# Expert slots: six of eight column blocks turned by DMA transposes of 16-bit planes, two by TensorE

### Which function is being tuned?

```python
xn = _layernorm(x)                                    # 6250 nodes x 256, f32
x = x + gnn(xn, edges) + mix(xn)                      # two SAGE layers on 100000 edges; linear attention and MLP
xf = _layernorm(x)
H = gelu(xf @ W1 + b1)                                # 256 -> 1024
probs = softmax(H @ Wg + bg)                          # 8 experts
assign = argmax(probs)
out = x + probs[assign] * (H @ Wd[assign] + bd[assign])
```

### What was edited?

Six of the eight 128-column blocks of `H` (`NW` = 768 columns) are stored in `hx_d` as two planes of 16-bit words, the low words and the high words of the f32 values; ScalarE makes the planes in a second pass over the tile. After a slot's gather, SyncE issues one DMA transpose of the 128 x 1536 words into `TP` (two buffers); VectorE copies the turned low words and ScalarE the turned high words into every second 16-bit place of `HT`, which gives the f32 values. TensorE turns the last two blocks, and ScalarE alone copies them. The eight logits are stored in the node's row (`HROW` grows from 1280 to 1288 values); each slot computes its softmax probability from them, and the gathers of probabilities, the table `prob_d` and the exponentials over `LG` ahead of the slots are gone. All first eight gathers are issued in a row.

```diff
-HROW = HID + C
+HROW = HID + C + NE
+ND = 6
+NW = ND * P
+STH = 32
...
+        planes = mbuf[:, HID:HID + NW].bitcast(U16).rearrange("p (k h) -> p k h", k=2)
+        TP = Gf[:, OB_SLOTS * C:OB_SLOTS * C + 2 * NW].bitcast(U16).rearrange("p (b k j t) -> p b k j t", b=2, k=2, j=ND)
+        HTw = [a[:, 0:ND, :].rearrange("p j t -> p (j t)").bitcast(U16).rearrange("p (j t k) -> p j t k", j=ND, k=2) for a in (HT, HT2)]
...
+            for i in range(SLOTS):
+                u, b = i % RB_SLOTS, i % 2
+                e.wait_ge(d_rb[u], i // RB_SLOTS * 16 + 16 + RB_BASE[u])
+                AT.wait(e, "e0", i, 2)
+                VT.wait(e, "e1", i, 2)
+                e.dma_start_transpose(TP[:, b].rearrange("p k j t -> p (k j) t"), RBw[:, u, 0:2 * NW]).then_inc(d_tp[b], 16)
...
 
             def gather_h(i):
                 u = i % RB_SLOTS
-                e.indirect_dma_start(RB[:, u, :], None, hx_d, bass.IndirectOffsetOnAxis(ap=node_g[:, i:i + 1], axis=0)
+                e.indirect_dma_start(RBw[:, u, :], None, hx_d, bass.IndirectOffsetOnAxis(ap=node_g[:, i:i + 1], axis=0)
                                      ).then_inc(d_rb[u], 16)
 
             def scatter(i):
...
-            def gather_p(i):
-                e.indirect_dma_start(prob_s[:, i:i + 1], None, prob_d, bass.IndirectOffsetOnAxis(ap=pidx[:, i:i + 1], axis=0)
-                                     ).then_inc(d_pr[i % RB_SLOTS], 16)
-            def evacuate(i, u):
-                PT.wait(e, "t1", i)
+            def low_words(i, u, turn):
+                e.wait_ge(d_tp[u % 2], turn * (RB_SLOTS // 2 * 16) + (u // 2 * 16 + 16 + TP_BASE[u % 2]))
                 PY.wait(e, "y", i, 2)
-                VT.done(e.tensor_copy((HT, HT2)[u % 2][:, HJ // 2:, :].rearrange("p j t -> p (j t)"), (B5, B7)[u % 2][:]), "e1")
-
-            def result(i, u, turn, round_):
+                VT.done(e.tensor_copy(HTw[u % 2][:, :, :, 0], TP[:, u % 2, 0]), "e1")
+
+            def negative_max(i, u):
+                if not isinstance(i, int) or i > 1:
+                    VS.wait(e, "sum", i, 2)
+                VN.done(e.tensor_reduce(sm[:, u % 2, 0:1], RB[:, u, HID + C:HROW], AX.X, ALU.max, negate=True), "max")
+
+            def probability(i, u):
+                AE.wait(e, "exp", i)
+                VS.done(e.tensor_reduce(sm[:, u % 2, 1:2], sm[:, u % 2, 2:2 + NE], AX.X, ALU.add), "sum")
+                VS.wait(e, "sum", i)
+                VS.done(e.reciprocal(prob_s[:, bass.ds(i, 1)], sm[:, u % 2, 1:2]), "prob")
+
+            def result(i, u, turn):
+                probability(i, u)
                 PY.wait(e, "y", i)
-                e.wait_ge(d_pr[u], round_ * 16 + (16 + PR_BASE[u]))
+                VS.wait(e, "prob", i)
                 if turn is not None:
                     e.wait_ge(d_out[u % OB_SLOTS], turn)
                     hold(e)
                 VO.done(e.scalar_tensor_tensor(o_sb[:, u % OB_SLOTS, :], (B6, FT)[u % 2][:, 0:C],
-                                               prob_s[:, bass.ds(i, 1)], RB[:, u, HID:HROW], ALU.mult, ALU.add), "o")
+                                               prob_s[:, bass.ds(i, 1)], RB[:, u, HID:HID + C], ALU.mult, ALU.add), "o")
...
                 def hid(t):
                     PQ2.wait(e, "t1", t, 1)
-                    e.wait_ge(d_sth, t * 16 + OPENED)
+                    e.wait_ge(d_sth, t * STH + OPENED)
                     for b in range(2):
                         PG2.wait(e, f"h{b}", t)
                         AG2.done(e.activation(Hb[:, b * 512:b * 512 + 512], pb[4 + b][:], ACT.Gelu), f"g{b}")
                     AG2.wait(e, "g1", t)
-                    e.dma_start(hx_d[rows(t), 0:HID], Hb).then_inc(d_sth, 16)
+                    AG2.done(e.activation(planes, Hb[:, 0:NW].bitcast(U16).rearrange("p (h k) -> p k h", k=2), ACT.Copy), "pl")
+                    e.dma_start(hx_d[rows(t), 2 * NW:2 * HID], Hb[:, NW:HID].bitcast(U16)).then_inc(d_sth, 16)
+                    AG2.wait(e, "pl", t)
+                    e.dma_start(hx_d[rows(t), 0:2 * NW], planes.rearrange("p k h -> p (k h)")).then_inc(d_sth, 16)
 
                 def store(t):
                     VX2.wait(e, "x2", t)
                     if t > 0:
                         e.wait_ge(d_store2, 16 * t)
-                    e.dma_start(hx_d[rows(t), HID:HROW], res[:, bass.ds(t, 1), :].rearrange("p a c -> p (a c)")
+                    e.dma_start(hx_d[rows(t), 2 * HID:2 * (HID + C)], res[:, bass.ds(t, 1), :].rearrange("p a c -> p (a c)").bitcast(U16)
                                 ).then_inc(d_store2, 16)
+
+                def store_logits(t):
+                    VL2.wait(e, "lg", t)
+                    e.dma_start(hx_d[rows(t), 2 * (HID + C):2 * HROW], LG[:, t, :].bitcast(U16)).then_inc(d_lgst, 16)
...
-            e.wait_ge(s_lmax, 1)
-            e.activation(LG[:], LG[:], ACT.Exp).then_inc(a_rt, 1)
-            e.wait_ge(s_prob, PROB_BASE + 1)
-            e.dma_start(prob_d.rearrange("(p t) o -> p (t o)", t=TILES), prob[:]).then_inc(d_prob, 16)
-
-            for first, jj in turns(e, SLOTS // 2):
-                for u in range(2):
-                    i = jj * 2 + u
+
+            def exponents(i, u):
+                VN.wait(e, "max", i)
+                AE.done(e.activation(sm[:, u % 2, 2:2 + NE], RB[:, u, HID + C:HROW], ACT.Exp, bias=sm[:, u % 2, 0:1]), "exp")
+
+            for first, jj in turns(e, SLOTS // RB_SLOTS):
+                for u in range(RB_SLOTS):
+                    i = jj * RB_SLOTS + u
+                    if not (first and u == 0):
+                        exponents(i - 1, (u - 1) % RB_SLOTS)
                     PT.wait(e, "t0", i)
                     PY.wait(e, "y", i, 2)
-                    AT.done(e.activation((HT, HT2)[u][:, 0:HJ // 2, :].rearrange("p j t -> p (j t)"), (B4, FO)[u][:], ACT.Copy), "e0")
+                    e.activation((HT, HT2)[u % 2][:, ND:, :].rearrange("p j t -> p (j t)"), (B4, FO)[u % 2][:, 0:HID - NW], ACT.Copy)
+                    e.wait_ge(d_tp[u % 2], jj * (RB_SLOTS // 2 * 16) + (u // 2 * 16 + 16 + TP_BASE[u % 2]))
+                    AT.done(e.activation(HTw[u % 2][:, :, :, 1], TP[:, u % 2, 1], ACT.Copy), "e0")
+            exponents(SLOTS - 1, RB_SLOTS - 1)
 
 
         @block.tensor
@@ -1849,12 +1870,10 @@
             e.wait_ge(s_et, 1)
             def slotT(i, u, turn):
                 e.wait_ge(d_rb[u], turn * 16 + (16 + RB_BASE[u]))
-                for b in range(2):
-                    (AT, VT)[b].wait(e, ("e0", "e1")[b], i, 2)
-                    for q in range(4):
-                        ins = e.transpose(((B4, B5), (FO, B7))[u % 2][b][:, q * P:(q + 1) * P],
-                                          RB[:, u, (b * 4 + q) * P:(b * 4 + q + 1) * P], ident[:])
-                    PT.done(ins, f"t{b}")
+                AT.wait(e, "e0", i, 2)
+                for q in range(HJ - ND):
+                    ins = e.transpose((B4, FO)[u % 2][:, q * P:(q + 1) * P], RB[:, u, NW + q * P:NW + (q + 1) * P], ident[:])
+                PT.done(ins, "t0")
...
                 for j in range(HJ):
                     if j == 0:
                         AT.wait(e, "e0", i)
-                    elif j == HJ // 2:
                         VT.wait(e, "e1", i)
```

More of the change, by code:

```diff
@@ L19 @@
 import concourse.mybir as mybir
-F32, F16, BF16, I32 = mybir.dt.float32, mybir.dt.float16, mybir.dt.bfloat16, mybir.dt.int32
+F32, F16, BF16, I32, U16 = mybir.dt.float32, mybir.dt.float16, mybir.dt.bfloat16, mybir.dt.int32, mybir.dt.uint16
 ALU, ACT, AX = mybir.AluOpType, mybir.ActivationFunctionType, mybir.AxisListType
@@ L191, in build @@
         ck_d = dram("ck_d", [2 * P])
-        hx_d = dram("hx_d", [TILES * P, HROW])
-        prob_d = dram("prob_d", [P * TILES, 1])
+        hx_d = dram("hx_d", [TILES * P, 2 * HROW], U16)
         res = sb("res", [P, TILES, C])
@@ L335, in build @@
         etf, et = sb("etf", [1, SLOTS]), sb("et", [1, SLOTS], I32)
-        prob = sb("prob", [P, TILES])
+        sm = sb("sm", [P, 2, 2 + NE])
         Sf = S.rearrange("p a b c -> p (a b c)").bitcast(F32)
@@ L352, in build @@
         prob_s, place = sb("prob_s", [P, SLOTS]), sb("place", [P, SLOTS])
-        pidx, pint = hT.rearrange("p h t -> p (h t)")[:, 0:SLOTS].bitcast(I32), hT.rearrange("p h t -> p (h t)")[:, 64:64 + SLOTS].bitcast(I32)
         RB = res.rearrange("p a c -> p (a c)")[:, 0:RB_SLOTS * HROW].rearrange("p (t c) -> p t c", c=HROW)
+        RBw = res.rearrange("p a c -> p (a c)")[:, 0:RB_SLOTS * HROW].bitcast(U16).rearrange("p (t c) -> p t c", c=2 * HROW)
         o_sb = Gf[:, 0:OB_SLOTS * C].rearrange("p (t c) -> p t c", c=C)
+        planes = mbuf[:, HID:HID + NW].bitcast(U16).rearrange("p (k h) -> p k h", k=2)
+        TP = Gf[:, OB_SLOTS * C:OB_SLOTS * C + 2 * NW].bitcast(U16).rearrange("p (b k j t) -> p b k j t", b=2, k=2, j=ND)
+        HTw = [a[:, 0:ND, :].rearrange("p j t -> p (j t)").bitcast(U16).rearrange("p (j t k) -> p j t k", j=ND, k=2) for a in (HT, HT2)]
```

(61 more changed lines are left out.)

### What does the profiler show before the change?

How to read it: one execution, slowest core, us unless ns; L and a number is a source line. 1 busy time by engine, 2 the same in 40 slices (tenths; PEclk the granted TensorE clock), 3 DMA queues, 4 the chain that set the end, 5 groups by cost and what they waited for, 6 DMA issues and landing times.

```text
span 2377.5 us, 54521 instructions
## 1 busy us (share of the span) xinstructions
PE 1899.3 (80%) x9541; PEld 1171.1 (49%) x9542; DVE 1154.7 (49%) x3216; ACT 545.1 (23%) x1242; POOL 1683.3 (71%) x1781
## 2 busy tenths in 40 slices
PE   3799999888788888786899999987665553679998
PEld 2356555554455555552455555444332221358887
DVE  8545554434577777774655455553332221442222
ACT  6434444333222222221122222221110000101111
POOL 6777777777777777757777777777777777256663
PEclk9999999999789998897999999998876665779999
DMA  7444444444444444434454545554444343375552
GB/s 218 137 131 131 134 131 127 129 127 123 136 141 140 138 135 142 140 102 140 150 164 153 163 153 162 153 154 137 133 131 121 117 121 108 111 245 179 165 164 72
DMA packets 168270, 336.21 MB, mean 141 GB/s; under 512 B 43125, under 2 KB 102999, under 8 KB 168117
## 3 DMA queue, kind: packets, MB, share of 16 engines
q0 software_dynamic: 86560, 245.35, 35.7%
q10 hardware_dynamic: 42774, 58.38, 7.2%
q1 hardware_dynamic: 38786, 31.12, 4.4%
HBM read 274.01 MB, written 58.75 MB: 140 GB/s over the span
## 4 chain that ended last, share of the span: by engine, by line
PE 41%; POOL 20%; issue 15%; DVE 14%; DVEq 4%; DMA 2%; ACT 1%; POOLq 1%; SPq 1%; ACTq 1%
POOL big L774 20%; PE bank L593 14%; PE bank L1867 8%; PE bank L1632 8%; PE bank L1855 2%; PE bank L1638 2%; PE bank L1790 2%; DVEq L527 1%; PE bank L1662 1%; PE bank L1657 1%; DVE m_s L1105 1%; DVE res L1135 1%; DVE bank L1099 1%; DVE lnt L1107 1%; DMA big<-hh_d,edges 1%
## 5 line engine op out<-in xcount | busy, mean ns | idle before, releaser
L774 POOL DMA_INDIRECT big<-xh_d,edges x771 | 737.5, 957 | 240.4 <-issue 227.8
L774 POOL DMA_INDIRECT big<-hh_d,edges x771 | 731.7, 949 | 242.7 <-issue 227.1
L1632 PE MATMUL bank<-big,S 128*128 x1960 | 583.9, 424 | 228.1 <-SPq L645 190.4
L977 DVE SCALAR_TENSOR_TENSOR S<-edges,tv,bank 128x512 f16<-128x512 f32 x490 | 365.4, 747 | 440.7 <-PE bank L1632 256.7
L1632 PEld LDWEIGHTS bank<-big,S 128*128 128x128 f16 x1960 | 203.1, 104 | 513.3 <-issue 371.1
L1630 PE MATMUL bank<-ones,S 128*128 128x1 f16 x980 | 166.4, 170 | 74.0 <-DVE S L977 42.9
L593 PE MATMUL bank<-turned,x1T 128*128 128x512 f32 x392 | 194.9, 619 | 0.0
L1630 PEld LDWEIGHTS bank<-ones,S 128*128 128x128 f16 x980 | 96.2, 98 | 87.7 <-issue 45.6
L1556 ACT ACTIVATE x1T<-bank 128x256 f32<-128x256 f32 x49 | 18.8, 383 | 505.9 <-PE bank L1638 499.7
L1353 DVE SCALAR_TENSOR_TENSOR big<-bank,prob_s,res 128x256 f32<-128x256 f32 x56 | 27.1, 484 | 183.0 <-PE bank L1869 183.0
L783 POOL DMA_INDIRECT res<-hx_d,node_g x56 | 54.1, 967 | 77.0 <-DVEq L1325 58.9
(11 more groups left out here) (242 smaller groups left out, 2896.8 us busy)
## 6 DMA issues: line engine op xcount, KB each, us to landing
hx_d<-mbuf ACTq DMA_DIRECT2D x49, 512.0 KB
big<-xh_d,edges POOLq DMA_INDIRECT x771
big<-hh_d,edges POOLq DMA_INDIRECT x771
st<-xh_d SPq DMA_DIRECT2D x768, 1.0 KB
ik<-hh_d SPq DMA_DIRECT2D x768, 1.0 KB
ik<-xh_d SPq DMA_DIRECT2D x640, 1.0 KB
st<-hh_d SPq DMA_DIRECT2D x640, 1.0 KB
big<-in_fwd_dram SPq DMA_DIRECT2D x8, 1024.0 KB, 11.8
```

The source lines that it names most:

```text
L774: e.indirect_dma_start(GS[layer][:, r, n % SC, :], None, table, bass.IndirectOffsetOnAxis(ap=srcx[:, n:n + 1], axis=0)).then_inc(d_g[r], 16)
L977: VI.done(e.scalar_tensor_tensor(S[:, walk.u, :, :], dst[:, bass.ds(c * SC, SC)].unsqueeze(2).to_broadcast([P, SC, P]), tv[:, bass.ds(k, 1 ...
L1632: ins = e.matmul(AGG[:], S[:, walk.u, j, :], GS[layer][:, bass.ds(slot, 1), j, :].rearrange("p a c -> p (a c)"), start=False, stop=False, ...
```

### What were the times without the change?

| | value |
|---|---|
| time of the kernel (median of the runs) and span of the profiled execution | 2378.32 us, 2377.5 us |
| TensorE (PE) busy over the span | 1899.3 us, 80% |
| GpSimd (POOL) busy over the span | 1683.3 us, 71% |
| L774, gathers of the second layer: busy, mean of one | 731.7 us, 949 ns |
| the same, idle before them, of that for nothing the profile shows | 242.7 us, 227.1 us |
| L1867, products of the slots, the two HT buffers | 102.4 us and 101.4 us busy |
| L1570, ScalarE gelu in the second layer, mean of one | 597 ns |
| ScalarE busy over the span | 545.1 us, 23% |
| DMA queue of indirect gathers and scatters (q0) | 245.35 MB, 35.7% of 16 engines |

### What was expected?

TensorE was taken to set the pace in the 56 end slots, with the DMA deciding whether the gain holds. 43 + 1 - 5 = 39 us off gave near 2340 us; predicted 2342 us, range 2330 to 2425 us.

### Did it help?

The kernel now needs 1.9% more time.

The changed kernel takes 2423.41 us (median of four runs, 2417.17 to 2430.72) against 2377.39 us for the one before beside it (four runs, 2375.8 to 2378.65): ratio 1.0192, 95% interval 1.0178 to 1.0205. It is 46 us slower. The profiled execution is the fastest of the four, with a span of 2415.4 us.

What follows compares the result with a forecast made beforehand.

Steps and rivals of the forecast that it cites:

- What TensorE would give back: In the 56 end slots, six of eight transposes leave TensorE: 0.77 us a slot, step 4.69 to 3.92, 43 us off.
- What the other parts cost: Second-layer ScalarE pass, about 1.5 us a tile, hides; slot copies, 1.3 us ScalarE and 1.5 us VectorE, fit under products.
- the 1 us that I expected from dropping the steps of the probabilities: Ahead of the slots, dropping the probability steps saves about 1 us.
- the forecast sum of 2340: Whole kernel: 43 + 1 - 5 = 39 us off, near 2340 us.
- At the same rate per byte a transpose would add 1.25 us, which makes 3.4 us of a step of 3.92: it fits: DMA engines in the slots: 2.1 us busy per step at 142 GB/s, plus 1.25 us per transpose, stays under the step.
- The start: First slot waits for its gather (6.27 us), then transpose and copies: about 5 us more than before.
- The way to slower that the prediction named: In the slots, small-piece transposes cost 5.5 us each, step grows 0.8 us, kernel 2428 us; chance of slower overall 0.38.

### Why was the prediction wrong?

The main cause of the 46 us is the DMA transposes beside the slots' gathers, in the same DMA engines. With the transposes left out and all the rest of the change kept, the kernel took 2338.8 us; with the transposes kept and the gathers from slot 8 on cut to 32 bytes a row, 2358.3 us; with both, 2423.4 us. The first two are single runs, but the differences are several times the spread of the change's runs (2417 to 2431 us).

- **What TensorE would give back: mechanism right, size a little off.** I took 0.77 us a slot, a step of 3.92 us in place of 4.69. Without the transposes in the DMA the step was 4.04 us; the two transposes left on TensorE take 0.37 us and not a quarter of 1.02. The 55 steps from the first product to the last fell from 257.9 to 223.6 us, 34 us less, where 43 were forecast for 56 slots.
- **What the other parts cost: right.** The second pass of ScalarE in the second layer (1.48 us a tile; forecast 1.5) hides: the first slot's gather is issued at 2097.72 us against 2097.73 before. So the 1 us that I expected from dropping the steps of the probabilities doesn't show either. The copies (1.07 us on ScalarE and 0.62 on VectorE; forecast 1.3 and 1.5) and the softmax in the slots hide too: without the transposes TensorE was busy throughout from 2115 to 2290 us. That this kernel's 2338.8 us lie by the forecast sum of 2340 is in part luck: the sum has 5 us for the transposes' start, which this kernel doesn't pay, and they make up for part of the 9 us that TensorE gave back less.
- **"At the same rate per byte a transpose would add 1.25 us, which makes 3.4 us of a step of 3.92: it fits": the step that failed.** Both terms were too small. The 2.1 us of gathers and scatters came from a stretch that runs to the end of the kernel, and the last eight slots issue no gathers. In a stretch of the kernel before in which every slot gathers, the DMA share is 0.54 and not 0.45, 2.5 us of a step of 4.69 (2150 to 2320 us, the row below this list). Without the transposes it was 2.5 us as well (0.62 of 4.04). The 1.25 us took a rate per byte that was read off gathered rows of 5 KB, where the transposes move pieces of 256 bytes. Nearly alone, a transpose took 2.17 us of all 16 engines; beside the gathers it took 3.26 us. Whether the small pieces or the turning itself make it dear was not tested. 2.5 + 2.17 = 4.7 us stand in place of the forecast's 3.4, over the 4.04 us of TensorE's step, and the measured mean step was 5.22 us. With four blocks turned instead of six, the steps were TensorE's 4.26 us (in 2130 to 2320 us of the span TensorE was busy throughout) and the kernel took 2364.6 us, ratio 0.9951 (0.9934 to 0.9967) to before.
- **The start: the wait forecast, its size wrong.** Forecast were 5 us more to the first product, measured 12.3 (21.8 against 9.5 from the first gather's issue). What was left out is what lies ahead of the transpose: the change issues eight gathers in a row, and the first transpose, issued when the first gather has landed, took 16 us while the other seven came in at 288 GB/s. When five of them were held back until transposes had landed, the first transpose took 6.2 us and the first product came 12.1 us after the first gather's issue. With four blocks that start didn't make the kernel faster (2368.9 us against 2364.6): a stall of 25 us came right behind it.
- **The way to slower that the prediction named** (a transpose of 5.5 us sets the step alone, 2428 us) had nearly the time, by chance, but not the cause: with hardly any gathers beside it a transpose is fast enough, and the steps were TensorE's 4.04 us. Nor is it too few buffers: with four for the turned words in place of two the kernel took 2436.8 us.

```profile
2150.00:2320.00 170.00, 170.00 (x909) 140.72 (x908) 43.30 (x74) 22.09 (x37) 105.90 (x110) 1.00 0.54 168
```

The Trainium skill, DMA: Bandwidth & Descriptors, section "Latency and other measured facts", has 261 GB/s for a DMA transpose with a non-contiguous middle dimension; 393 KB would be 1.5 us by it (an estimate from that page). This case has 393 KB in 2.17 us of the engines' time, 181 GB/s, nearly alone, and 121 GB/s beside gathers, and the measurement decides. The Trainium skill, on the same page under "Rules for kernel authors", says that DMAs of all issuing engines run on the same 16 DMA engines and interleave. The traces agree, as SyncE's transposes and GpSimd's transfers slow each other though they are in two queues: a transpose goes from 2.17 to 3.26 us, and the packets of GpSimd's queue take 874 us of the engines with the transposes (36.2% of 2415.4 us) and 839 without (35.9% of 2336.9), for the same 245.55 MB.

Open: why the engines pass between two regimes. The same mixture ran at 268 GB/s with TensorE never idle (2284 to 2304 us) and at 118 GB/s with TensorE idle for more than half (2153 to 2175 us). With six blocks and the held-back start, eight slots in a row kept TensorE's pace at 289 GB/s:

```profile
2298.00:2330.00 32.00, 32.00 (x153) 25.52 (x152) 10.59 (x40) 12.21 (x24) 16.09 (x16) 1.00 1.10 289
```

Capacity alone doesn't explain the stalls, as the rate falls where work is waiting. No run here isolates what starts or ends such a stall.

### What carries over to other kernels?

Work that moves from TensorE to the DMA isn't free because the DMA share looks low. Take the share from a stretch with the full load, turn it into us of a step, add the new packets at their own price, and hold the sum against the new, shorter step. Here six blocks made 2.5 + 2.17 = 4.7 us against 4.04 and gave a slower kernel than none; four made 2.5 + 1.45 = 3.95 us (1.45 is an estimate, four sixths of 2.17) against 4.26 and gave a faster one. These are two points of one kernel, and stalls came with four blocks too. And prefetches issued all at once stand in front of the first transfer that depends on them: the first transpose took 16 us with eight gathers issued and 6.2 us with three.

### What was not expected of the hardware?

- A DMA share above 1 doesn't mean a limit: 1.05 (four blocks) and 1.11 (six) went with a TensorE that was busy throughout. The rate tells more: 244 and 268 GB/s there, 118 and 57 GB/s in stalls at shares of 1.26 and 1.25.
- More DMA transposes in flight beside gathers (four buffers in place of two) made fewer but longer stalls (up to 31 us), and the transposes' engine time rose: the share of SyncE's queue went from 11.9% to 12.5% of the span for the same bytes.
- The time scatters where stalls come: 2417 to 2431 us for the change and 2419 to 2446 with four buffers, against 2363 to 2366 with four blocks, where none came after the start.
